# Gathers of 128, 127, 126 and 124 rows in turn, with the sync engine fetching the rows left over

## The chip, the core and the metric

The kernel runs on one core of a Trainium2 chip. The metric is the device time of one execution in microseconds (us). The core has TensorE (PE, matrix products), VectorE (DVE), ScalarE (ACT), GpSimd (POOL), and the sync engine (SP), which computes nothing: it issues transfers and handles registers. All transfers run on 16 shared DMA engines.

## The reference

2048 samples, each with 32 sparse fields. For every sample one row of 64 floats is looked up in each field's table, and the rows are combined:

```python
emb = tables[jnp.arange(F)[None, :], sparse]        # (2048, 32, 64), F = 32, V = 6250
Lz = einsum('bfe,dfe->bd', emb, Wz) + bz
inner = einsum('bie,bje->bij', emb, emb)
Lp_inner = einsum('bij,dij->bd', inner, Wpi) + bpi
s = emb.sum(axis=1); outer = s[:, :, None] * s[:, None, :]
Lp_outer = einsum('bij,dij->bd', outer, Wpo) + bpo
L1 = Lz + Lp_inner + Lp_outer + B1
h = tanh(concat([L1, dense]) @ W1 + b1); h = tanh(h @ W2 + b2); out = h @ W3 + b3
```

A lookup with a negative index counts from the table's end. The tables seen as one list have 200,000 rows of 256 bytes; 65,536 of them are read.

## The kernel before, in words

The batch is worked in 16 tiles of 128 samples. A tile needs 4096 rows of the tables, which stand in `emb[partition, parity, chunk, 64]`: 32 chunks of 128 rows, one row per partition, and two buffers (`parity`) that alternate between tiles. The chunks are taken in four quarters of 8.

- **POOL** (L176 to L201) gathers: one indirect transfer for each chunk (L180), with the 128 row numbers of that chunk in `row_no`. So 32 gathers a tile, 512 in all. Before a tile's gathers it waits for `row_no_ready`, which DVE posts when the tile two before has been read, and runs one small TENSOR_TENSOR (L189) as a gate.
- **PE** (`transposes`, L205) waits for the semaphore `gathered[parity][j]` of quarter j, which counts its 8 gathers, and transposes it. `grams` forms the inner products. Between the quarters of tile t, PE does the contractions of tile t-1: `contract_linear` (L236), `contract_inner` (L245), `contract_outer` (L254), then the small layers (L263 to L279). This order is written out in `step`.
- **DVE** copies the transposed quarter (`embT`, L381), sums over fields (L383), and after the fourth quarter writes `s_twice` (L396), which posts `s_ready`. In the step of tile t it forms `pairs` of tile t-1 (`form_pairs`, L402) right after the first quarter's copy, and waits there for `rot_loaded`. What stands behind it on DVE are the grams and quarters 1 to 3 of tile t, so PE waits for them too.
- **SP** loads indices, constants and weights in the prologue (L146 to L160, 15 transfers). Then, for each tile, it waits for `s_ready`, stores `s_twice` to a scratch in DRAM (L165), waits for that store, and loads it back twice, shifted, as `s_rot` (L171). That is what `form_pairs` waits for.

Of the kernel before, what the change touches and what calls it, by code (L numbers as in the profile page):

```python
# [6 lines left out]
ALU = mybir.AluOpType  # L7
ACT = mybir.ActivationFunctionType
F32 = mybir.dt.float32
I32 = mybir.dt.int32  # L10
AX_X = mybir.AxisListType.X

P = 128
NQ = 4
DMA_INC = 16


def build_rec(nc, sparse_t, dense_t, tables, wz_t, wpi_t, wpo_a, wpo_b, w1, w2, w3,
              bias_cols, b3, ident, field_base, out):
    F, V, E = tables.shape  # L20
    B = out.shape[0]
# [4 lines left out]
    NT = B // TB  # L26
    SPC = P // F
    CALLS = TB // SPC
    CQ = CALLS // NQ
# [7 lines left out]
    rows = tables.rearrange("f v e -> (f v) e")  # L37

    with ExitStack() as ctx:  # L39
        def sb(name, shape, dt=F32):  # L40
            return ctx.enter_context(nc.sbuf_tensor(name, shape, dt))
# [4 lines left out]
        def sem(name):  # L46
            return ctx.enter_context(nc.semaphore(name))
# [22 lines left out]
        from_end = sb("from_end", [P, NT * CALLS])  # L70
        rows_all = sb("rows_all", [P, NT * CALLS], I32)
        row_no = sb("row_no", [P, 2, CALLS], I32)
        pool_gate_in = sb("pool_gate_in", [P, 1], I32)
        pool_gate_out = sb("pool_gate_out", [P, 1], I32)

        emb = sb("emb", [P, 2, CALLS, E])
# [34 lines left out]
        mirror_in_psum = sem("mirror_in_psum")  # L111
        s_in_psum = sem("s_in_psum")
        row_no_ready = sem("row_no_ready")
        gate_cleared = sem("gate_cleared")
        gathered = [[sem(f"gathered{b}{j}") for j in range(NQ)] for b in range(2)]
        transposed = sem("transposed")
# [20 lines left out]
        def quarter(t, j):  # L137

            return t * NQ + (j + 1)
# [3 lines left out]
        @block.sync  # L143
        def _(sp):

            sp.dma_start(raw[:, 0:CALLS], sparse_t[:, 0:CALLS]).then_inc(raw_loaded, DMA_INC)  # L146
            sp.dma_start(base_sb[:], field_base).then_inc(base_loaded, DMA_INC)
            sp.dma_start(raw[:, CALLS:], sparse_t[:, CALLS:]).then_inc(raw_rest_loaded, DMA_INC)
            sp.dma_start(id_sb[:], ident).then_inc(id_loaded, DMA_INC)
            sp.dma_start(bias_sb[:], bias_cols).then_inc(bias_loaded, DMA_INC)  # L150
            sp.dma_start(wz_sb[:], wz_t).then_inc(wz_loaded, DMA_INC)
            sp.dma_start(wpi_sb[:], wpi_t).then_inc(wpi_loaded, DMA_INC)
            sp.dma_start(wpo_sb[:], wpo_a).then_inc(wpo_loaded, DMA_INC)
            sp.dma_start(wpo_mirror[:], wpo_b).then_inc(wpo_loaded, DMA_INC)
            sp.dma_start(w1_sb[:], w1[0:D1, :].rearrange("(c p) n -> p c n", p=P)).then_inc(mlp_loaded, DMA_INC)
            sp.dma_start(w1_dense[:], w1[D1:, :]).then_inc(mlp_loaded, DMA_INC)
            sp.dma_start(w2_sb[:], w2.rearrange("(c p) n -> p c n", p=P)).then_inc(mlp_loaded, DMA_INC)
            sp.dma_start(w3_sb[:], w3).then_inc(mlp_loaded, DMA_INC)
            sp.dma_start(dense_sb[:], dense_t).then_inc(mlp_loaded, DMA_INC)
            sp.dma_start(b3_sb[:], b3.rearrange("(a n) -> a n", a=1)).then_inc(mlp_loaded, DMA_INC)  # L160

            with sp.Fori(0, NT) as t:

                sp.wait_ge(s_ready, t + 1)
                sp.dma_start(s_dram, s_twice[:]).then_inc(s_stored, DMA_INC)  # L165
                sp.wait_ge(s_stored, (t + 1) * DMA_INC)
                for h in range(2):
                    chunks = NR - h
                    src = bass.AP(tensor=s_dram.tensor, offset=h * TB,
                                  ap=[[TB, E], [2 * TB, chunks], [1, TB]])  # L170
                    sp.dma_start(s_rot[h * E:(h + 1) * E, 0:chunks, :], src).then_inc(rot_loaded, DMA_INC)  # L171
            sp.wait_ge(y_ready, 1 + NT)
            sp.dma_start(out.rearrange("(a n) -> a n", a=1), y_sb[:]).then_inc(out_stored, DMA_INC)
            sp.wait_ge(out_stored, DMA_INC)

        @block.gpsimd  # L176
        def _(pool):
            def gather(parity):
                for c in range(CALLS):
                    nc.gpsimd.indirect_dma_start(  # L180
                        out=emb[:, parity, c, :], out_offset=None, in_=rows,
                        in_offset=bass.IndirectOffsetOnAxis(ap=row_no[:, parity, c:c + 1], axis=0),
                    ).then_inc(gathered[parity][c // CQ], DMA_INC)

            def gather_next(t, parity):


                pool.wait_ge(row_no_ready, t + 1)
                nc.gpsimd.tensor_tensor(pool_gate_out[:], pool_gate_in[:], pool_gate_in[:],  # L189
                                        ALU.add).then_inc(gate_cleared, 1)  # L190
                gather(parity)

            nc.gpsimd.memset(pool_gate_in[:], 0).then_inc(gate_cleared, 1)
            pool.wait_ge(gate_cleared, 1)
            pool.wait_ge(row_no_ready, 1)
            gather(0)
            pool.wait_ge(row_no_ready, 2)
            gather(1)
            with pool.Fori(0, NT // 2 - 1) as u:  # L199
                gather_next(u * 2 + 2, 0)  # L200
                gather_next(u * 2 + 3, 1)  # L201

        @block.tensor
        def _(pe):
            def transposes(t, parity, use, j):  # L205

                pe.wait_ge(gathered[parity][j], use * (CQ * DMA_INC))
                if not (isinstance(t, int) and t == 0 and j < 2):

                    pe.wait_ge(embT_ready, quarter(t, j - 2))  # L210
                for k in range(PQ):
                    c = j * CQ + 2 * k
                    mm = nc.tensor.transpose(ps_t[:, j % 2, k * P:(k + 1) * P],  # L213
                                             emb[:, parity, c:c + 2, :].rearrange("p c e -> p (c e)"), id_sb[:])
                mm.then_inc(transposed, 1)
# [68 lines left out]
            def step(t, parity, use):  # L284


                before = 1 - parity
                contract_linear(t - 1, before, 0, LIN1)
                transposes(t, parity, use, 0)
                contract_linear(t - 1, before, LIN1, LIN)  # L290
                grams(t, 0)
                contract_inner(t - 1, before, 0, INN1)
                transposes(t, parity, use, 1)
                contract_inner(t - 1, before, INN1, INN)
                grams(t, 1)
                contract_outer(t - 1, 0, OUT1)
                transposes(t, parity, use, 2)
                contract_outer(t - 1, OUT1, OUT)
                grams(t, 2)
                layer1(t - 1)  # L300
                transposes(t, parity, use, 3)
                layer2(t - 1)
                grams(t, 3)
                layer3(t - 1)
# [13 lines left out]
            t, parity = NT - 1, 1  # L318
# [18 lines left out]
        def _(dve):  # L337
# [9 lines left out]
            def number_rows(dst, lo, hi):  # L347
                return nc.vector.scalar_tensor_tensor(
                    out=dst, in0=bounded[:, lo:hi], scalar=base_sb[:, 0:1], in1=from_end[:, lo:hi],
                    op0=ALU.add, op1=ALU.add)  # L350
# [14 lines left out]
            number_rows(row_no[:, 1, :], CALLS, 2 * CALLS).then_inc(row_no_ready, 1)  # L365
            number_rows(rows_all[:, CALLS:], CALLS, NT * CALLS).then_inc(rows_step, 1)
            dve.wait_ge(rows_step, 5)

            dve.wait_ge(bias_loaded, DMA_INC)
            nc.vector.tensor_tensor(l1_half[:, 0, :], bias_sb[:, 0:DH], bias_sb[:, DH:2 * DH],  # L370
# [205 lines left out]
```

## Time and profile before

| what | value |
|---|---|
| time before, median of 2 runs | 681.75 us (681.26 to 682.24) |
| the profiled execution's own time | 684.39 us |
| its span in the trace | 682.6 us |
| PE busy | 526.0 us, 77% |
| POOL busy | 487.8 us, 71%, 531 instructions |
| ACT busy | 329.8 us, 48% |
| DVE busy | 295.1 us, 43% |
| mean granted TensorE clock | 0.899 |

The span is what the trace holds of the execution; about 1.8 us lie around it. Transfers are recorded by their issue, so an engine that only issues transfers shows as idle in the table of busy engines, apart from POOL, whose gathers are instructions of its own and are counted. SP has no line there. A "releaser" is what ended an engine's idle time.

### The profile page before, as it was taken

The page shows a single profiled execution, that of the slowest core. Times are in us where ns is not written, and L with a number is a line of the kernel's source. Part 1 is how long each engine was busy: PE and PEld are TensorE (multiplying, and loading weights), DVE is VectorE, ACT ScalarE, POOL GpSimd, SP SyncE. Part 2 cuts the span into 40 slices and gives each one's busy share as a digit, 9 for nine tenths or more (in the row PEclk, how much of TensorE's full clock was granted, in tenths as well). Part 3 has the DMA queues.
Part 4 walks back from the last instruction along what each step waited for, and adds up shares of the span by engine and source line. Part 5 has one row for each costly group of instructions (what it writes and reads, how often), then busy time and mean ns, then how long its engine had stood idle before and what let it go on. Part 6 is the DMA issues. An engine that isn't in the chain of part 4 may idle for free.

```text
span 682.6 us, 11306 instructions
## 1 busy us (share of the span) xinstructions
PE 526.0 (77%) x4192; PEld 480.5 (70%) x4192; DVE 295.1 (43%) x800; ACT 329.8 (48%) x858; POOL 487.8 (71%) x531
## 2 busy tenths in 40 slices
PE   0335969887796978688598878878798797878897
PEld 0225959786795868678597767767687696768786
DVE  1254536454353545344254434435543443543430
ACT  0453646554363555445356455445644454553530
POOL 5777777777777777777777777777777777777600
PEclk9999999698798979889888898969798897978978
DMA  8614151321415132141412315141141415115130
GB/s 311 229 30 92 27 94 28 66 55 25 94 27 92 27 66 53 27 92 27 93 26 59 61 27 93 26 94 25 34 87 25 94 25 94 27 29 92 26 68 0
DMA packets 55059, 43.83 MB, mean 64 GB/s; under 512 B 9700, under 2 KB 46324, under 8 KB 54516
## 3 DMA queue, kind: packets, MB, share of 16 engines
q1 hardware_dynamic: 38660, 26.84, 18.3%
q0 software_dynamic: 16384, 16.81, 10.8%
q8 instruction: 8, 0.13, 0.1%
q14 instruction: 7, 0.05, 0.0%
HBM read 42.56 MB, written 1.06 MB: 64 GB/s over the span
## 4 chain that ended last, share of the span: by engine, by line
POOL 71%; issue 23%; PE 4%; DMA 1%; ACT 1%; POOLq 0%; DVE 0%; SPq 0%; DVEq 0%
POOL emb L180 71%; PE ps_l L236 1%; PE ps_l L254 1%; PE ps_l L245 1%; POOL pool_gate_out L189 0%; ACT linT L465 0%; DMA emb<-tables,row_no 0%; DMA base_sb<-field_base 0%; PE ps_mlp L266 0%; PE ps_mlp L273 0%; PE ps_mlp L279 0%; PE ps_t L213 0%; POOLq L39 0%; POOLq L199 0%; PE ps_mlp L263 0%
## 5 line engine op out<-in xcount | busy, mean ns | idle before, releaser
L180 POOL DMA_INDIRECT emb<-tables,row_no x512 | 484.6, 947 | 157.3 <-issue 153.5
L465 ACT COPY linT<-embT 64x256 f32<-64x256 f32 x256 | 162.9, 636 | 281.9 <-DVE embT L381 279.7
L381 DVE COPY embT<-ps_t 128x512 f32<-128x512 f32 x64 | 44.3, 692 | 280.3 <-PE ps_t L213 280.3
L236 PE MATMUL ps_l<-linT,wz_sb 128*128 128x128 f32 x1024 | 150.2, 317 | 9.4 <-DVE wpo_sb L439 9.1
L236 PEld LDWEIGHTS ps_l<-linT,wz_sb 128*128 128x128 f32 x1024 | 146.1, 231 | 15.1 <-issue 15.1
L333 ACT COPY gram<-ps_g 32x64 f32<-32x64 f32 x512 | 136.5, 267 | 39.3 <-PE ps_g L225 33.0
L333 DVE COPY gram<-ps_g 32x64 f32<-32x64 f32 x512 | 135.6, 265 | 36.8 <-PE ps_g L225 30.7
L213 PE MATMUL ps_t<-id_sb,emb 128*128 128x128 f32 x256 | 48.7, 322 | 123.5 <-DMA emb<-tables,row_no 123.5
L254 PE MATMUL ps_l<-pairs,wpo_sb 128*128 128x128 f32 (+1 forms) x1088 | 138.6, 282 | 0.0
L254 PEld LDWEIGHTS ps_l<-pairs,wpo_sb 128*128 128x128 f32 (+1 forms) x1088 | 128.7, 193 | 7.6
L213 PEld LDWEIGHTS ps_t<-id_sb,emb 128*128 128x128 f32 x256 | 32.9, 161 | 131.7 <-DMA emb<-tables,row_no 73.4
L225 PE MATMUL ps_g<-embT 64*128 64x128 f32 x1024 | 93.9, 327 | 4.4 <-DVE embT L381 4.3
L225 PEld LDWEIGHTS ps_g<-embT 64*128 64x128 f32 x1024 | 80.0, 226 | 13.5 <-DVE embT L381 10.2
L245 PE MATMUL ps_l<-gram,wpi_sb 128*128 128x128 f32 x512 | 63.8, 278 | 0.0
L245 PEld LDWEIGHTS ps_l<-gram,wpi_sb 128*128 128x128 f32 x512 | 59.5, 192 | 1.8
L383 DVE TENSOR_REDUCE s_half<-embT 128x16 f32<-128x512 f32 x64 | 43.9, 686 | 2.2
L402 DVE TENSOR_TENSOR pairs<-s_rot,ps_mlp 128x2048 f32<-128x2048 f32 x16 | 36.4, 2278 | 6.8 <-DMA s_rot<-s_scratch 6.8
L410 DVE TENSOR_SCALAR l<-ps_l,l_bias 128x128 f32<-128x128 f32 x32 | 9.7, 346 | 47.1 <-PE ps_l L254 47.1
L266 PE MATMUL ps_mlp<-l,w_sb 128*128 128x128 f32 x128 | 22.8, 300 | 0.0
L475 ACT ACTIVATE h<-ps_mlp,bias_sb 128x128 f32<-128x128 f32 x32 | 10.0, 364 | 22.3 <-PE ps_mlp L266 21.9
L279 PE MATMUL ps_mlp<-h,w_sb 128*1 128x128 f32 x32 | 8.1, 348 | 15.2 <-ACT h L480 15.2
L266 PEld LDWEIGHTS ps_mlp<-l,w_sb 128*128 128x128 f32 x128 | 16.7, 190 | 3.9
(30 smaller groups left out, 109.4 us busy)
## 6 DMA issues: line engine op xcount, KB each, us to landing
s_rot<-s_scratch SPq DMA_DIRECT2D x16, 544.0 KB, 5.4
emb<-tables,row_no POOLq DMA_INDIRECT x512, 2.4
s_rot<-s_scratch SPq DMA_DIRECT2D x16, 512.0 KB, 7.7
wpo_sb<-wpo_a SPq DMA_DIRECT2D x1, 2176.0 KB, 16.6
wpo_mirror<-wpo_b SPq DMA_DIRECT2D x1, 2176.0 KB, 22.0
wz_sb<-wz_t SPq DMA_DIRECT2D x1, 2048.0 KB, 8.7
wpi_sb<-wpi_t SPq DMA_DIRECT2D x1, 1024.0 KB, 10.9
s_scratch<-s_twice SPq DMA_DIRECT2D x16, 64.0 KB
```

What stands on the lines that cost most here:

```text
L180: nc.gpsimd.indirect_dma_start(out=emb[:, parity, c, :], out_offset=None, in_=rows, in_offset=bass.IndirectOffsetOnAxis(ap=row_no[:, parit ...
L213: mm = nc.tensor.transpose(ps_t[:, j % 2, k * P:(k + 1) * P], emb[:, parity, c:c + 2, :].rearrange("p c e -> p (c e)"), id_sb[:])
L225: mm = nc.tensor.matmul(ps_g[:, j % 2, h * PQ + k, :], x, x, start=True, stop=True)
L236: nc.tensor.matmul(ps_l1[:, d, :], wz_sb[:, f, d * P:(d + 1) * P], linT[:, parity, f, :], start=(i == 0), stop=False)
L245: nc.tensor.matmul(ps_l1[:, d, :], wpi_sb[:, j, d * P:(d + 1) * P], gram[:, parity, j, :], start=False, stop=False)
L254: mm = nc.tensor.matmul(ps_l1[:, d, :], wpo_sb[0:k, c, d * P:(d + 1) * P], pairs[0:k, c, :], start=False, stop=(i == DH * NR - 1))
L266: mm = nc.tensor.matmul(ps_mlp[:, m, :], w1_sb[:, k, m * P:(m + 1) * P], l1[:, k, :], start=False, stop=(k == DH - 1))
L333: last = copy(dst, src)
L381: nc.vector.tensor_copy(embT[:, j, :], ps_t[:, j % 2, :]).then_inc(embT_ready, 1)
L383: nc.vector.reduce_sum(s_half[:, j, :], embT[:, j, :].rearrange("p (s f) -> p s f", f=F), AX_X).then_inc(sum_ready, 1)
L402: nc.vector.tensor_tensor(pairs[:, 0:NR - 1, :], s_rot[:, 0:NR - 1, :], ps_s.unsqueeze(1).to_broadcast([P, NR - 1, TB]), ALU.mult)
L465: last = nc.scalar.copy(linT[g * E:(g + 1) * E, parity, :, c0:c0 + SQ], src)
```

## The change

In each group of four chunks POOL now gathers 128, 127, 126 and 124 rows. The 0, 1, 2 and 4 rows left over (the last partitions of the chunk) are fetched by SP, one transfer of 1 x 64 floats for each row: 7 for four chunks, 14 for a quarter, 56 for a tile, 896 in all. SP gets the row numbers from a table `sp_rows` in SBUF that DVE computes in the prologue, with four more instructions on one partition, from two more small loads of SP. SP reads up to 16 of them at a time into registers (TENSOR_LOAD), multiplies one into an address, and issues the transfer. PE waits for a second semaphore, `sp_gathered`, for each quarter. The count of gathers, 32 a tile, stays.

```diff
+SP_LOAD = 16
+POOL_ROWS = [128, 127, 126, 124] * 8
+SP_PLACES = [(c, p) for c, n in enumerate(POOL_ROWS) for p in range(n, P)]
+SP_ROWS = len(SP_PLACES)
...
+            sp.dma_start(sp_raw[:], sparse_sp).then_inc(sp_index_loaded, DMA_INC)
+            sp.dma_start(sp_base[:], base_sp).then_inc(sp_index_loaded, DMA_INC)
...
-            with sp.Fori(0, NT) as t:
-
+            def fetch_rows(t, parity):
+                for k in range(0, SP_ROWS, SP_LOAD):
+                    n = min(SP_LOAD, SP_ROWS - k)
+                    _, row = nc.values_load_multi_w_load_instructions(
+                        sp_rows[0:1, bass.ds(t, 1), k:k + n].rearrange("p a n -> p (a n)"),
+                        engines=[mybir.EngineType.SP], min_val=0, max_val=F * V - 1,
+                        skip_runtime_bounds_check_because="DVE bounds every row number to its field's rows")
+                    for i in range(n):
+                        c, p = SP_PLACES[k + i]
+                        sp.dma_start(emb[p:p + 1, parity, c, :],
+                                     rows[bass.ds(row[i], 1), :]).then_inc(sp_gathered[parity][c // CQ], DMA_INC)
+
+            def send_sums(t):
                 sp.wait_ge(s_ready, t + 1)
                 sp.dma_start(s_dram, s_twice[:]).then_inc(s_stored, DMA_INC)
...
+            sp.wait_ge(sp_rows_step, 4)
+            fetch_rows(0, 0)
+            fetch_rows(1, 1)
+            with sp.Fori(0, NT // 2 - 1) as u:
+                send_sums(u * 2)
+                fetch_rows(u * 2 + 2, 0)
+                send_sums(u * 2 + 1)
+                fetch_rows(u * 2 + 3, 1)
+            send_sums(NT - 2)
+            send_sums(NT - 1)
...
                 for c in range(CALLS):
+                    n = POOL_ROWS[c]
                     nc.gpsimd.indirect_dma_start(
-                        out=emb[:, parity, c, :], out_offset=None, in_=rows,
-                        in_offset=bass.IndirectOffsetOnAxis(ap=row_no[:, parity, c:c + 1], axis=0),
+                        out=emb[0:n, parity, c, :], out_offset=None, in_=rows,
+                        in_offset=bass.IndirectOffsetOnAxis(ap=row_no[0:n, parity, c:c + 1], axis=0),
                     ).then_inc(gathered[parity][c // CQ], DMA_INC)
...
                 pe.wait_ge(gathered[parity][j], use * (CQ * DMA_INC))
+                if sp_in_quarter[j]:
+                    pe.wait_ge(sp_gathered[parity][j], use * (sp_in_quarter[j] * DMA_INC))
...
+            dve.wait_ge(sp_index_loaded, 2 * DMA_INC)
+            nc.vector.tensor_scalar(sp_bounded[:], sp_raw[:], float(-V), float(V - 1),
+                                    ALU.max, ALU.min).then_inc(sp_rows_step, 1)
```

On SP, in the loop over the tiles, the order before is this (L165 the store of the sums, L171 the two loads of them):

```order
L165 DMA s_scratch<-s_twice 128x128 [waits s_ready]
L166 REGISTER_ALU
L171 DMA s_rot<-s_scratch 64x17x128 [waits s_stored]
L171 DMA s_rot<-s_scratch 64x16x128
L162 REGISTER_ALU
```

After the change, the same place in the loop, with the first of the rows that follow the sums (L180 loads 16 row numbers into registers; the ISA instruction of L186 forms the address):

```order
L191 DMA s_scratch<-s_twice 128x128 [waits s_ready]
L192 REGISTER_ALU
L197 DMA s_rot<-s_scratch 64x17x128 [waits s_stored]
L197 DMA s_rot<-s_scratch 64x16x128
L180 ISA
L180 TENSOR_LOAD sp_rows
L186 ISA
L186 DMA emb<-tables 1x64
```

The last two rows then stand 56 times, with a load of registers before the 1st, 17th, 33rd and 49th, before the next tile's store of its sums comes. In the prologue that whole block of 56 stands twice ahead of the first store of sums.

On POOL, the gathers of a tile after the gate, which were 32 rows alike of 128x64, now read:

```order
L227 TENSOR_TENSOR pool_gate_out<-pool_gate_in 128x1 [waits row_no_ready]
L218 DMA emb<-tables,row_no 128x64
L218 DMA emb<-tables,row_no 127x64
L218 DMA emb<-tables,row_no 126x64
L218 DMA emb<-tables,row_no 124x64
L218 DMA emb<-tables,row_no 128x64
```

Nothing moved on POOL; only the partitions that each gather covers changed.

## Rows read from the trace of the kernel before

**Rows 1.** The page: busy time, share of the span and count of POOL and PE.
```profile
PE 526.0 (77%) x4192; PEld 480.5 (70%) x4192; DVE 295.1 (43%) x800; ACT 329.8 (48%) x858; POOL 487.8 (71%) x531
```
**Rows 2.** The page: the chain that ended last, by engine.
```profile
POOL 71%; issue 23%; PE 4%; DMA 1%; ACT 1%; POOLq 0%; DVE 0%; SPq 0%; DVEq 0%
```
**Rows 3.** The page's groups: busy, mean ns of one, then idle before and its releaser.
```profile
L180 POOL DMA_INDIRECT emb<-tables,row_no x512 | 484.6, 947 | 157.3 <-issue 153.5
```
**Rows 4.** The tile emb: gather durations (ns, min/median/max) and time to landing.
```profile
L180 POOL DMA_INDIRECT emb<-tables,row_no x512: 941/947/1213, 4.5 to 645.5; - x171
...
DMA to landing us min/median/max: 2.2/2.4/7.6
```
**Rows 5.** POOL's timeline around the gate of one tile: start, duration, idle before.
```profile
324.38 0.94 POOL L180 DMA_INDIRECT emb<-tables,row_no  x1 [0.30 <-issue]
325.41 0.21 POOL L189 TENSOR_TENSOR pool_gate_out<-pool_gate_in 128x1 int32<-128x1 int32 x1
325.77 0.96 POOL L180 DMA_INDIRECT emb<-tables,row_no  x1 [0.15 <-issue]
327.04 0.95 POOL L180 DMA_INDIRECT emb<-tables,row_no  x1 [0.30 <-issue]
```
**Rows 6.** Waits: engine and line, waited for, us in total, times, longest.
```profile
PE ps_t L213 <- DMA emb<-tables,row_no: 123.5, 42, 20.9
```
**Rows 7.** Timeline around the last gather of the kernel.
```profile
645.53 0.94 POOL L180 DMA_INDIRECT emb<-tables,row_no  x1 [0.30 <-issue]
648.00 1.11 PE L213 MATMUL ps_t<-id_sb,emb 128*128 128x128 f32 x4 [2.67 <-DMA emb<-tables,row_no]
```
**Rows 8.** SP's issues, prologue and first tile: start, duration of the issue.
```profile
2.11 0.43 SPq L149 DMA_DIRECT2D id_sb<-ident  x1
2.58 0.43 SPq L150 DMA_DIRECT2D bias_sb<-bias_cols  x1
...
7.59 1.42 SPq L159 DMA_DIRECT2D dense_sb<-dense_t  x1
9.05 0.67 SPq L160 DMA_DIRECT2D b_sb<-b  x1
49.53 0.36 SPq L165 DMA_DIRECT2D s_scratch<-s_twice  x1
```
**Rows 9.** SP's issues at the end, the last two tiles.
```profile
611.23 0.32 SPq L165 DMA_DIRECT2D s_scratch<-s_twice  x1
613.20 1.31 SPq L171 DMA_DIRECT2D s_rot<-s_scratch  x2
651.43 0.33 SPq L165 DMA_DIRECT2D s_scratch<-s_twice  x1
652.98 1.30 SPq L171 DMA_DIRECT2D s_rot<-s_scratch  x2
680.81 0.26 SPq L173 DMA_DIRECT2D out<-y_sb  x1
```
**Rows 10.** SP's own waits: what it waited for, us in total, times, longest.
```profile
SPq L165 <- DVE s_twice L396: 590.5, 16, 39.6
SPq L171 <- DMA s_scratch<-s_twice: 20.6, 16, 1.6
```
**Rows 11.** Line L171: its landing times, s_rot.
```profile
DMA to landing us min/median/max: 5.2/6.6/8.4
```
**Rows 12.** DVE's timeline: pairs and sums of one tile, pairs of the last but one.
```profile
343.35 2.28 DVE L402 TENSOR_TENSOR pairs<-s_rot,ps_mlp 128x2048 f32<-128x2048 f32 x1
...
369.06 0.90 DVE L396 COPY s_twice<-s_half 64x64 f32<-64x64 f32 x4
...
624.65 2.28 DVE L402 TENSOR_TENSOR pairs<-s_rot,ps_mlp 128x2048 f32<-128x2048 f32 x1
```
**Rows 13.** Stretches: length, busy us (count) of each engine, clock, DMA share, GB/s.
```profile
10.00:20.00 10.00, 0.00 (x0) 0.00 (x0) 0.00 (x0) 0.00 (x0) 7.56 (x9) 1.00 1.01 401
20.00:30.00 10.00, 3.21 (x21) 2.55 (x21) 3.45 (x10) 4.59 (x12) 7.56 (x9) 1.00 0.81 267
30.00:40.00 10.00, 6.34 (x40) 4.95 (x40) 4.84 (x12) 6.68 (x16) 7.56 (x9) 1.00 0.11 26
325.00:365.00 40.00, 33.07 (x262) 30.56 (x262) 18.17 (x49) 19.74 (x52) 30.30 (x34) 0.87 0.26 54
```

More of the change, by code:

```diff
@@ L15, with build_rec @@
 DMA_INC = 16
-def build_rec(nc, sparse_t, dense_t, tables, wz_t, wpi_t, wpo_a, wpo_b, w1, w2, w3,
+SP_LOAD = 16
+POOL_ROWS = [128, 127, 126, 124] * 8
+SP_PLACES = [(c, p) for c, n in enumerate(POOL_ROWS) for p in range(n, P)]
+SP_ROWS = len(SP_PLACES)
+def build_rec(nc, sparse_t, sparse_sp, base_sp, dense_t, tables, wz_t, wpi_t, wpo_a, wpo_b, w1, w2, w3,
               bias_cols, b3, ident, field_base, out):
@@ L72, in build_rec @@
         row_no = sb("row_no", [P, 2, CALLS], I32)
+        sp_raw = sb("sp_raw", [1, NT, SP_ROWS], I32)
+        sp_base = sb("sp_base", [1, SP_ROWS])
+        sp_bounded = sb("sp_bounded", [1, NT, SP_ROWS])
+        sp_from_end = sb("sp_from_end", [1, NT, SP_ROWS])
+        sp_rows = sb("sp_rows", [1, NT, SP_ROWS], I32)
         pool_gate_in = sb("pool_gate_in", [P, 1], I32)
@@ L113, in build_rec @@
         row_no_ready = sem("row_no_ready")
+        sp_index_loaded = sem("sp_index_loaded")
+        sp_rows_step = sem("sp_rows_step")
+        sp_gathered = [[sem(f"sp_gathered{b}{j}") for j in range(NQ)] for b in range(2)]
+        sp_in_quarter = [sum(c // CQ == j for c, _ in SP_PLACES) for j in range(NQ)]
         gate_cleared = sem("gate_cleared")
@@ L367, in _ @@
             dve.wait_ge(rows_step, 5)
+            dve.wait_ge(sp_index_loaded, 2 * DMA_INC)
+            nc.vector.tensor_scalar(sp_bounded[:], sp_raw[:], float(-V), float(V - 1),
+                                    ALU.max, ALU.min).then_inc(sp_rows_step, 1)
+            dve.wait_ge(sp_rows_step, 1)
+            nc.vector.tensor_scalar(sp_from_end[:], sp_bounded[:], 0.0, float(V),
+                                    ALU.is_lt, ALU.mult).then_inc(sp_rows_step, 1)
+            nc.vector.tensor_tensor(sp_bounded[:], sp_bounded[:],
+                                    sp_base[:].unsqueeze(1).to_broadcast([1, NT, SP_ROWS]),
+                                    ALU.add).then_inc(sp_rows_step, 1)
+            dve.wait_ge(sp_rows_step, 3)
+            nc.vector.tensor_tensor(sp_rows[:], sp_bounded[:], sp_from_end[:], ALU.add).then_inc(sp_rows_step, 1)
             dve.wait_ge(bias_loaded, DMA_INC)
@@ L561 @@
     bias_cols = np.concatenate([columns(a[n]) for n in ("bz", "bpi", "bpo", "B1", "b1", "b2")], axis=1)
+    per_tile = sparse.reshape(P, B // P, -1)
+    sp_c, sp_p = (np.array(x) for x in zip(*SP_PLACES))
     arrays = {
-        "sparse_t": sparse, "dense_t": a["dense"].T, "tables": a["tables"], "wz_t": wz, "wpi_t": wpi,
+        "sparse_t": sparse, "sparse_sp": per_tile[sp_p, :, sp_c].T.reshape(1, B // P, SP_ROWS),
+        "base_sp": (sp_p % F * V).astype(np.float32).reshape(1, SP_ROWS),
+        "dense_t": a["dense"].T, "tables": a["tables"], "wz_t": wz, "wpi_t": wpi,
         "wpo_a": wpo_a, "wpo_b": wpo_b, "w1": a["w1"], "w2": a["w2"], "w3": a["w3"],
```

## The prediction, made before the changed kernel was run

> **What bounds the kernel now.** I read the page first: PE is busy longest [rows 1], but the chain that ended last is POOL with 71% and "issue" with 23% [rows 2]. Its groups say what that is: 512 gathers of 947 ns, and 157.3 us of idle before them that nothing released [rows 3]. So a gather costs POOL 484.6/512 = 0.95 us plus 0.30 us, and POOL's timeline shows them back to back at 1.25 us, with about 0.15 us more at the gate of a tile [rows 5]. A tile takes 32 x 1.25 = 40 us, and 16 tiles take it from 4.5 to 646.5 us [rows 4, 7]. The waits agree: PE stood 123.5 us before the gathers' landings [rows 6], and in a tile's 40 us it is busy 33 [rows 13]. Behind the last gather stand 36 us of landing, transposes and the last contractions, which no gather shortens.
>
> SP is nearly idle: of 682.6 us it waits 590.5 for the sums [rows 10]. Each tile it spends 3.3 us on them, from the store at 611.23 to the end of the second load's issue at 614.51 [rows 9].
>
> **What POOL gains.** Rows gathered per tile fall from 4096 to 4040. If all 947 ns went by rows, one row would cost 7.4 ns, so 56 rows give 0.41 us a tile and 6.6 us in all. If a gather of this size is fixed in cost, the gain is 0. All 512 gathers of before have one size, so no row tells. The 0.30 us of issue stays, 512 times. I take the middle, 3.3 us, with 0 to 6.6 as its bounds. Even the best is 1.0%.
>
> **What SP pays.** F is the time of one tile's 56 rows: 56 x (transfer issue + gap + register instruction with its gap) + 4 register loads. The gap between issues is 0.04 us (2.11 + 0.43 to 2.58 [rows 8]); for the register instruction, which no row here shows, I take two such gaps, 0.08. For the issue of a one-partition transfer the nearest rows are 0.26 us (`out`, from SBUF, queue quiet) and 0.67 us (`b_sb`, into SBUF, behind the weights); a 128-partition store is 0.32 to 0.36, a 128-partition load 0.43 [rows 8, 9]. I take 0.33, near the quiet one-row end, since in the loop nothing stands in the queue. A register load appears nowhere. It must fetch from memory and come back: below, one gap, 0.04; above, a transfer's landing, 2.4 us [rows 4]; I take 1.2, the time between the store's issue end and the next issue, which holds a full round trip (651.76 to 652.98 [rows 9]).
>
> - Middle: 56 x 0.45 + 4 x 1.2 = 30 us.
> - Low: 56 x 0.38 + 4 x 0.04 = 21 us.
> - High: 56 x 0.79 + 4 x 2.4 = 54 us.
>
> The Trainium skill, "DMA: Bandwidth & Descriptors", Latency and other measured facts, puts the floor of such a register load at about 600 ns; by it the four are 2.4 us and F would be 27.6. The skill's "Runtime: NRT & Kernel Launch", Instruction fetch mechanics, speaks against the change: about 200 ns for each register even in bulk. By it 56 registers are an estimated 11.2 us, F would be 36.4 and the end 704 by the rule below. No run so far shows either.
>
> **When F decides.** SP starts fetching at 9.7 us plus two more loads of 0.47, so 10.7. It fetches twice, then alternates sums (3.3 us) and rows. The last fetch ends at 10.7 + 16F + 14 x 3.3 = 57 + 16F, and only then come the sums of tile 14. From their store's issue to the landing of `s_rot` it is 2.6 + 6.6 = 9.2 us [rows 9, 11]. DVE forms these pairs at 624.65 [rows 12], some 618 if POOL gains its most. So the SP path is hidden while 57 + 16F + 9.2 is under 618: **F under 34.5 us**. At F = 30 the last fetch would end at 537, were it never to wait; in truth SP falls back to waiting for the sums, as F + 3.3 = 33 is under the tile's 40. Above 34.5 the end follows SP: last fetch + 9.2 + pairs to sums of the last tile (343.35 to 369.99, less the 2 us for which PE waits there for a gather: 24.5) + 31.2 from its store at 651.43 to the end, which makes **122 + 16F**. Each 0.1 us on one row's price moves F by 5.6 us and the end by 90.
>
> **The start.** The first rows are queued behind the weights, which keep the DMA engines full until about 30 us [rows 13]. So the first transposes come near 31 instead of 21 us, and the sums of tile 0 are sent only after both fetches, near 71 instead of 49.5. DVE stands in `form_pairs` of tile 0, and behind it quarters 1 to 3 of tile 1, until about 80; their gathers end at 85 anyway. POOL needs the release of tile 1's buffer only at 125. PE has 7 us a tile to catch up, so I cost this at nothing. The cover is gone if F passes 37, where rule 122 + 16F governs already. The four DVE instructions stand in DVE's idle prologue. PE's second wait costs a gap of 0.04 us in 64 places, on an engine that waits there anyway; at the last quarter it is nothing that the measurement can tell. The fetched rows are there a tile early.
>
> The sum against the profiled execution: 684.39 - 3.3 = 681.1; that execution was 2.6 us above the median of the runs, so against the median 681.75 - 3.3 = **678.5 us**.
>
> **Rivals.**
> 1. *SP becomes the bound* (slower). Place: `send_sums` stands behind 56 fetches on SP, so `s_rot` comes late and DVE stands in `form_pairs`. Price 122 + 16F once F passes 34.5: with an issue of 0.43 as the loads have, and loads of registers at 1.2, F = 56 x 0.55 + 4.8 = 35.6 and the end is 692; with 2.4 for the register loads F = 40.4 and 768; at the high end 986. For it: three of the five rows of issues are 0.36 or more, and a register address may add to them. Against: the one-partition transfer in a quiet queue took 0.26. By 2% slower is meant 695, F = 35.8. Chance 0.34, most of it between 700 and 800.
> 2. *Counts that don't divide among the 16 DMA engines cost POOL more* (slower). 384 of 512 gathers change their count. Price from the spread of rows 4: at 1213 ns, the longest seen, they cost 384 x 0.266 = 102 us and the end is 784; it decides above 36 ns each. For it: only that no odd count was ever seen here. Against: a count of rows is all that changes. Chance 0.09. The Trainium skill, "DMA: Bandwidth & Descriptors", Why a DMA increments its semaphore by 16 and not by 1, says a transfer uses the largest number of engines up to 16 that divides its rows: 16, 1, 14 and 4 here. No trace so far shows such a count. By that rule the transfer of a 127-row gather would land later, under the two gathers of 1.25 us that follow it in its group, so it would change the landing and not POOL's time.
> 3. *The same irregularity makes a gather cheaper than by its rows*, as fewer engines are to be addressed: 384 gathers at 947 - 60 save 23 us, end 659. Chance 0.08.
> 4. *No effect on POOL and SP hidden*: 681.8. It lies in my forecast's own range, 674 to 683.
>
> **How the numbers follow.** Forecast with rival 4: 0.46. Rival 1: 0.34, rival 2: 0.09, rival 3: 0.08; small mishaps of a per cent 0.03. A measurement tells about 2% from no change. Faster by over 2%: 0.08. Within: 0.46 plus 0.03, rounded to 0.49. Slower: 0.43. The likeliest one's own range is 674 to 684. For 8 in 10 the range must take in most of rival 1: up to 770 (F = 40.5), which leaves 0.12 above, and down to 668, which leaves 0.08 below.
>
> **What would show it.** POOL's gathers still back to back, means between 930 and 947 ns by count. SP's issues of `emb<-tables` near 0.33 us, one row every 0.45, a tile's 56 in about 30 us, and SP still waiting for the sums, some 6 us a tile. `form_pairs` not waiting beyond the first tile. I am wrong if SP's wait for the sums has gone and DVE's pairs wait for `s_rot` in every tile (rival 1), or if POOL's mean moved by over 36 ns.

## The result, and the profile after

The change makes the kernel slower: 941.32 us (940.84 to 941.8, 2 runs) against 681.75, a ratio of 1.381 with a 95% interval of 1.375 to 1.387. The prediction was 678.5 us with a range up to 770. The profiled execution has a span of 940.0 us where it had 682.6, so 257.4 us more.

The page of the kernel after: busy time, the chain that ended last, the costliest group, and the DMA queues.

```profile
PE 583.8 (62%) x4192; PEld 533.6 (57%) x4192; DVE 301.1 (32%) x804; ACT 329.7 (35%) x858; POOL 744.5 (79%) x531
...
q0 software_dynamic: 32768, 17.76, 22.2%
...
POOL 79%; issue 16%; PE 3%; DMA 1%; ACT 0%; POOLq 0%; DVE 0%; SPq 0%; DVEq 0%
...
L218 POOL DMA_INDIRECT emb<-tables,row_no x512 | 741.3, 1448 | 157.4 <-issue 153.7
```

Against [rows 1] to [rows 3] POOL has moved most: 512 gathers now keep it 741.3 us where they kept it 484.6. That is 256.7 of the 257.4 us. The idle time before them stayed (157.4 for 157.3), and so did the chain, which is POOL's. PE is busy 57.8 us longer for the same 4192 matmuls, at a mean granted clock of 0.807 instead of 0.899. That doesn't make PE the bound: it waits for landings of gathers for 286.5 us in all, where it waited 123.5 [rows 6]. Queue q0 holds POOL's gathers: 32,768 packets, where the page of before had half as many:

```profile
q0 software_dynamic: 16384, 16.81, 10.8%
```

POOL's timeline in the kernel after, five gathers in a row. The counts are 128, 127, 126, 124 and 128 rows:

```profile
300.21 0.96 POOL L218 DMA_INDIRECT emb<-tables,row_no  x1 [0.30 <-issue]
301.48 2.54 POOL L218 DMA_INDIRECT emb<-tables,row_no  x1 [0.30 <-issue]
304.32 0.98 POOL L218 DMA_INDIRECT emb<-tables,row_no  x1 [0.30 <-issue]
305.61 1.29 POOL L218 DMA_INDIRECT emb<-tables,row_no  x1 [0.30 <-issue]
307.20 0.97 POOL L218 DMA_INDIRECT emb<-tables,row_no  x1 [0.30 <-issue]
```

[Rows 5] had 0.95 for each. A gather with one row less takes 1.6 us more, one with two rows less nearly nothing more, one with four rows less 0.34 more. It repeats through the trace: the medians of the four counts are 967, 2539, 979 and 1295 ns. Four in turn now cost 5.78 us of POOL instead of 3.79, and 1.99 x 128 groups is 255 us.

SP's own waits in the kernel after:

```profile
SPq L191 <- DVE s_twice L448: 325.1, 15, 51.9
SPq L197 <- DMA s_scratch<-s_twice: 34.7, 16, 2.6
```

SP still waits 325 us for the sums, as the prediction wanted, but now behind a POOL that takes 56 us a tile.

Four numbers suggest a rule. Let k be the largest number up to 16 that divides the row count n, as in the prediction's rival 2: it is 16, 1, 14 and 4. Then n/k is 8, 127, 9 and 31, and a line of 842 ns + 13.1 ns x n/k gives 947, 2506, 960 and 1248. Measured are 947 (128 rows in the kernel before; 967 here), 2539, 979 and 1295. With two constants for four numbers the line is a guess so far. The rest tests this (theory A) against its rivals: SP's 896 small transfers disturb POOL (B), SP's path is the bound (C), any irregular count takes a slow way (D), the number of DMA engines itself sets the time (E).

### The profile page after: what moved, and what is told of

It is laid out like the page before. It is cut to its first block, busy times and chain, and to the rows that moved or that the text cites. A ratio compares the mean times of both kernels' runs of the same rounds, so it can differ in the third digit from the quotient of the medians.

```text
span 940.0 us, 14109 instructions
## 1 busy us (share of the span) xinstructions
PE 583.8 (62%) x4192; PEld 533.6 (57%) x4192; DVE 301.1 (32%) x804; ACT 329.7 (35%) x858; POOL 744.5 (79%) x531
## 3 DMA queue, kind: packets, MB, share of 16 engines
q0 software_dynamic: 32768, 17.76, 22.2%
## 4 chain that ended last, share of the span: by engine, by line
POOL 79%; issue 16%; PE 3%; DMA 1%; ACT 0%; POOLq 0%; DVE 0%; SPq 0%; DVEq 0%
POOL emb L218 79%; PE ps_l L276 1%; PE ps_l L294 1%; PE ps_l L285 0%; DMA emb<-tables,row_no 0%; POOL pool_gate_out L227 0%; ACT linT L517 0%; DMA base_sb<-field_base 0%; PE ps_mlp L306 0%; PE ps_mlp L313 0%; PE ps_mlp L319 0%; PE ps_t L253 0%; POOLq L43 0%; POOLq L237 0%; PE ps_mlp L303 0%
## 5 line engine op out<-in xcount | busy, mean ns | idle before, releaser
L218 POOL DMA_INDIRECT emb<-tables,row_no x512 | 741.3, 1448 | 157.4 <-issue 153.7
L253 PE MATMUL ps_t<-id_sb,emb 128*128 128x128 f32 x256 | 64.5, 399 | 323.2 <-DMA emb<-tables,row_no 286.5
L253 PEld LDWEIGHTS ps_t<-id_sb,emb 128*128 128x128 f32 x256 | 41.4, 199 | 335.1 <-DMA emb<-tables,row_no 218.0
L276 PE MATMUL ps_l<-linT,wz_sb 128*128 128x128 f32 x1024 | 162.2, 333 | 9.6 <-DVE wpo_sb L491 9.2
L276 PEld LDWEIGHTS ps_l<-linT,wz_sb 128*128 128x128 f32 x1024 | 158.9, 248 | 15.3 <-issue 15.3
L294 PE MATMUL ps_l<-pairs,wpo_sb 128*128 128x128 f32 (+1 forms) x1088 | 160.3, 311 | 0.0
L294 PEld LDWEIGHTS ps_l<-pairs,wpo_sb 128*128 128x128 f32 (+1 forms) x1088 | 151.7, 222 | 7.6
L285 PE MATMUL ps_l<-gram,wpi_sb 128*128 128x128 f32 x512 | 66.3, 285 | 0.0
L285 PEld LDWEIGHTS ps_l<-gram,wpi_sb 128*128 128x128 f32 x512 | 62.1, 198 | 1.8
L313 PE MATMUL ps_mlp<-h,w_sb 128*128 128x128 f32 x64 | 17.1, 422 | 0.7 <-ACT h L527 0.7
```

Source lines behind the costliest of these rows:

```text
L218: nc.gpsimd.indirect_dma_start(out=emb[0:n, parity, c, :], out_offset=None, in_=rows, in_offset=bass.IndirectOffsetOnAxis(ap=row_no[0:n, p ...
L276: nc.tensor.matmul(ps_l1[:, d, :], wz_sb[:, f, d * P:(d + 1) * P], linT[:, parity, f, :], start=(i == 0), stop=False)
L285: nc.tensor.matmul(ps_l1[:, d, :], wpi_sb[:, j, d * P:(d + 1) * P], gram[:, parity, j, :], start=False, stop=False)
L294: mm = nc.tensor.matmul(ps_l1[:, d, :], wpo_sb[0:k, c, d * P:(d + 1) * P], pairs[0:k, c, :], start=False, stop=(i == DH * NR - 1))
```

## Experiments

### The fetches without the counts

```diff
-                    n = POOL_ROWS[c]
+                    n = P
...
-                        sp.dma_start(emb[p:p + 1, parity, c, :],
+                        sp.dma_start(side[p:p + 1, parity, c, :],
```

> The new fetches of SP without the new counts: POOL gathers 128 rows each time as before, and SP's 56 rows of a tile go into a spare tile that nothing reads; PE still waits for them. Theory A (a gather's time on POOL is set by n/k, where k is the largest number up to 16 that divides its n rows: 842 ns + 13.1 ns x n/k, fitted to the four counts of the changed kernel) says the fetches cost nothing: POOL's gathers stay at 947 ns, a tile's 56 fetches take about 28 us (56 x 0.41 + 4 x 1.3), and the time is 682 to 685 us. Theory B (896 small transfers of SP disturb POOL or the DMA engines) says gathers longer than 947 ns and a time well above 700. Theory C (SP's own path is the bound once POOL is quick again) says F above 34.5 us and an end of 122 + 16F, over 700.

Measured: 683.65 us, ratio 1.0011 (1.0001 to 1.002). POOL and SP in this run, by the page's group, by the timeline of one tile on SP, by the line of the register loads (ns, min/median/max), and by SP's waits:

```profile
L219 POOL DMA_INDIRECT emb<-tables,row_no x512 | 485.1, 948 | 157.3 <-issue 153.6
```
```profile
331.27 0.36 SPq L192 DMA_DIRECT2D s_scratch<-s_twice  x1
332.85 1.33 SPq L198 DMA_DIRECT2D s_rot<-s_scratch  x2
335.82 26.88 SPq L187 DMA_DIRECT2D side<-tables  x56
```
```profile
L181 SPq TENSOR_LOAD <-sp_rows x64: 684/1144/1329, 10.6 to 598.8; - x64
```
```profile
SPq L192 <- DVE s_twice L449: 115.2, 13, 37.5
```

POOL is as before to 0.1%, and the time is above the kernel before by about 1 us, so B falls. From the end of the second sums load (334.18) to the last fetch (362.70) are 28.5 us for a tile's 56 rows, and SP waits another 115 us for sums over the run. It is not the bound even at POOL's old pace, so C falls for 56 rows.

### The counts without the fetches

```diff
+POOL_ROWS = [128, 127, 126, 124] * 8
...
+                    n = POOL_ROWS[c]
...
-                        out=emb[:, parity, c, :], out_offset=None, in_=rows,
-                        in_offset=bass.IndirectOffsetOnAxis(ap=row_no[:, parity, c:c + 1], axis=0),
+                        out=emb[0:n, parity, c, :], out_offset=None, in_=rows,
+                        in_offset=bass.IndirectOffsetOnAxis(ap=row_no[0:n, parity, c:c + 1], axis=0),
```

> The new counts without SP's fetches: the kernel before with gathers of 128, 127, 126 and 124 rows in turn; the rows left over are not fetched at all and stay at the zeros that DVE writes once at the start, so that part of the lookup is left out. Theory A says the whole loss is here: gathers of about 947, 2535, 979 and 1295 ns, and 935 to 945 us. Theory B says 947 ns or less for each and about 680 us.

Measured: 941.25 us, ratio 1.379 (1.377 to 1.382), and on the page

```profile
L183 POOL DMA_INDIRECT emb<-tables,row_no x512 | 740.3, 1446 | 159.5 <-issue 153.7
```

The whole loss stands here, with SP fetching no row at all.

### The same 56 rows taken off POOL in regular counts

```diff
-POOL_ROWS = [128, 127, 126, 124] * 8
+POOL_ROWS = ([128] * 7 + [112]) * 3 + [128] * 7 + [120]
```

> The change with the same 56 rows a tile fetched by SP, but cut from POOL in counts that divide well: in each quarter seven gathers of 128 rows and one of 112 (in the last quarter one of 120). Nothing is left out. Theory A says n/k is 8 or 7 throughout, gathers take 947 and 934 ns, SP stays hidden at 28 us a tile, and the time is 680 to 684 us, the kernel before to within half a per cent. If any count other than 128 were slow, 4 of 32 gathers at 1.3 to 2.5 us would add 20 to 100 us. If rows themselves were what POOL pays for (7.4 ns each), 675.

Measured: 684.42 us, ratio 1.0024 (1.0011 to 1.0037). Group and queue:

```profile
q0 software_dynamic: 16384, 16.58, 12.1%
...
L218 POOL DMA_INDIRECT emb<-tables,row_no x512 | 485.7, 949 | 157.5 <-issue 153.8
```

POOL gathers as many rows as in the changed kernel, and SP fetches as many. Only the counts differ: 257 us are gone, and q0 is back at 16,384 packets. Taking rows off a gather gains nothing either: the time is 1.9 us above the kernel before. The 48 gathers of 112 rows take 928 ns in the median and the 16 of 120 rows 989, where those of 128 take 944, so the savings and the losses cancel.

### Thirty-two counts in one run

```diff
+POOL_ROWS = [128, 112, 96, 80, 64, 48, 32, 16, 120, 105, 126, 98, 117, 104, 108, 121,
+             110, 119, 114, 125, 115, 124, 116, 123, 122, 127, 113, 97, 61, 31, 17, 9]
...
```

The rest is as in the run of the counts without the fetches; the other rows are left out of the lookup.

> A measurement of the count alone: the 32 gathers of a tile take 128, 112, 96, 80, 64, 48, 32, 16, 120, 105, 126, 98, 117, 104, 108, 121, 110, 119, 114, 125, 115, 124, 116, 123, 122, 127, 113, 97, 61, 31, 17 and 9 rows, in this order; the other rows are left out (zeros). Theory A (842 + 13.1 n/k): 947, 934, 921, 908, 894, 881, 868, 855 for the multiples of 16; 947 (120), 960 (126), 986 (121), 1065 (119), 1170 (125), 1248 (124), 1641 (122), 2506 (127), 2322 (113), 2113 (97), 1641 (61), 1248 (31), 1065 (17), 855 (9); 37.5 us busy a tile, 47.3 with the issues, so a span near 756 + 36 = 792 us. Theory D (any count that is not a multiple of 16 takes a slow way of its own, by rows): 120, 105, 117 and 104 would be slow too. Theory E (the number k of DMA engines itself, not the rows of each, sets the time): 127, 61, 31 and 17 would all take about 2.5 us.

Measured in one run: 813.36 us, a span of 811.5 for the 792 expected. POOL's timeline, from the 115-row gather to the last one of a tile (9 rows); then, after the gate, which is left out, the 128 rows of the next tile:

```profile
321.65 1.17 POOL L183 DMA_INDIRECT emb<-tables,row_no  x1 [0.30 <-issue]
323.12 1.31 POOL L183 DMA_INDIRECT emb<-tables,row_no  x1 [0.30 <-issue]
324.74 1.27 POOL L183 DMA_INDIRECT emb<-tables,row_no  x1 [0.30 <-issue]
326.31 1.41 POOL L183 DMA_INDIRECT emb<-tables,row_no  x1 [0.30 <-issue]
328.03 1.68 POOL L183 DMA_INDIRECT emb<-tables,row_no  x1 [0.30 <-issue]
330.01 2.55 POOL L183 DMA_INDIRECT emb<-tables,row_no  x1 [0.30 <-issue]
332.87 2.36 POOL L183 DMA_INDIRECT emb<-tables,row_no  x1 [0.30 <-issue]
335.53 2.15 POOL L183 DMA_INDIRECT emb<-tables,row_no  x1 [0.30 <-issue]
337.99 1.67 POOL L183 DMA_INDIRECT emb<-tables,row_no  x1 [0.30 <-issue]
339.96 1.26 POOL L183 DMA_INDIRECT emb<-tables,row_no  x1 [0.31 <-issue]
341.53 1.08 POOL L183 DMA_INDIRECT emb<-tables,row_no  x1 [0.30 <-issue]
342.92 0.88 POOL L183 DMA_INDIRECT emb<-tables,row_no  x1 [0.31 <-issue]
...
344.18 1.00 POOL L183 DMA_INDIRECT emb<-tables,row_no  x1 [0.16 <-issue]
```

Medians over the tiles for 13 of the counts, beside the line:

| rows | k | n/k | measured ns | line ns |
|---|---|---|---|---|
| 112 | 16 | 7 | 941 | 934 |
| 64 | 16 | 4 | 910 | 894 |
| 16 | 16 | 1 | 857 | 855 |
| 120 | 15 | 8 | 990 | 947 |
| 117 | 13 | 9 | 980 | 960 |
| 121 | 11 | 11 | 1019 | 986 |
| 119 | 7 | 17 | 1099 | 1065 |
| 17 | 1 | 17 | 1081 | 1065 |
| 124 | 4 | 31 | 1311 | 1248 |
| 31 | 1 | 31 | 1262 | 1248 |
| 122 | 2 | 61 | 1682 | 1641 |
| 61 | 1 | 61 | 1667 | 1641 |
| 127 | 1 | 127 | 2548 | 2506 |

The pairs with one n/k tell it apart: 17 and 119 rows cost within 2%, 61 and 122 within 1%, 31 and 124 within 4%. D falls: 117 or 104 rows are as good as 126. E falls: with k = 1 a gather takes 1.08 or 2.55 us, by its rows. The line is 0 to 5% low in the table, most for counts that aren't multiples of 16. The 128-row gather of this run, which follows the 9-row one and the gate, took 1002 ns, where the line has 947. In sum the gathers kept POOL 38.4 us a tile where the line has 37.5. That is 13.5 of the 19.5 us by which the forecast of the span was short.

### Rows of half the bytes

```diff
-    rows = tables.rearrange("f v e -> (f v) e")
+    rows = tables.rearrange("f v (h e) -> (f v h) e", h=2)
...
-                        out=emb[0:n, parity, c, :], out_offset=None, in_=rows,
+                        out=emb[0:n, parity, c, 0:E // 2], out_offset=None, in_=rows,
...
```

> Gathers of 128, 127, 126 and 124 rows in turn without SP's fetches, but each row is 128 bytes instead of 256 (the table seen as 400,000 half rows; half of the lookup's data and the rows left over are left out). It asks what the 13 ns for each row of n/k are. Theory A1 (POOL writes transfer descriptors for all DMA engines, as many for each as the busiest has, and pays for the writing): bytes don't matter, 947, 2535, 979 and 1295 ns stay within 2%. Theory A2 (POOL has to wait until the one DMA engine has moved the rows: in the changed kernel eight packets of 4 KB or less at about 0.3 us make 2.4 us, close to the 2.54 us): the 127-row gather falls clearly, to 1.3 to 2 us.

Measured in one run: 940.67 us. Four gathers in turn, from 128 rows on, and the queue:

```profile
301.42 0.97 POOL L183 DMA_INDIRECT emb<-tables,row_no  x1 [0.30 <-issue]
302.69 2.54 POOL L183 DMA_INDIRECT emb<-tables,row_no  x1 [0.30 <-issue]
305.53 0.97 POOL L183 DMA_INDIRECT emb<-tables,row_no  x1 [0.30 <-issue]
306.81 1.29 POOL L183 DMA_INDIRECT emb<-tables,row_no  x1 [0.30 <-issue]
```
```profile
q0 software_dynamic: 22528, 9.48, 20.3%
```

The bytes nearly halve (17.76 to 9.48 MB) and no gather changes. So POOL doesn't wait for the bytes of the one loaded engine (A2).

What it pays for can be seen in the changed kernel's packet records, counted by size. Beside the rows, and beside 8,192 packets of 4 bytes that the kernel before has too, there are 14,976 packets of 64 bytes, 3,456 of 60 and 256 of 36. A group of four gathers has thus 117, 27 and 2 of them. Filler elements of 4 bytes explain this to the last one. For 127 rows on one engine, each of the 15 others gets 127 fillers (seven packets of 16 and one of 15: 105 and 15 packets). For 124 rows on 4 engines, each of 12 gets 31 (12 of 64 bytes, 12 of 60). For 126 rows on 14 engines, 2 get 9 (36 bytes). By this count every one of the 16 engines gets n/k elements, real or filler, so a gather of 127 rows makes 2032 of them, one of 128 makes 128. The records don't name the engine of a packet; that the fillers are spread so is inferred from their numbers.

The same records say when the packets move. The four kinds of gather have 32, 144, 32 and 48 packets, those of 4 bytes included. When a 127-row gather ended on POOL, exactly as many q0 packets had started as the gathers before it have in all, in 117 of 128 cases; in the other 11 it was fewer. After all of those earlier ones, the next packet came 0.66 us or more behind the gather's end, 0.69 in the median. So no element of a gather is moved while POOL is at it, and the 13 ns for each step of 16 aren't a wait for the engines to move that gather's elements. That POOL spends them on writing the elements' entries fits both findings, but no run shows it directly.

### One irregular count at a time

The edit to the changed kernel is the list alone: `[128, 127, 128, 128] * 8`, `[128, 128, 126, 128] * 8`, `[128, 128, 128, 124] * 8`.

> The change with its 127-row gathers alone: POOL gathers 128, 127, 128, 128 rows in turn, SP fetches the 8 rows a tile left over. Theory A: 128 gathers at 2539 instead of 947 ns, 204 us, so about 886 us. If the number of different counts or SP's fetches mattered instead, under 720.

> The change with its 126-row gathers alone: 128, 128, 126, 128 rows in turn, SP fetches 16 rows a tile. Theory A (n/k = 9): 128 gathers at 979 instead of 947 ns, 4 us, so about 687 us. It is nearly as irregular a count as 127.

> The change with its 124-row gathers alone: 128, 128, 128, 124 rows in turn, SP fetches 32 rows a tile. Theory A (n/k = 31): 128 gathers at 1295 instead of 947 ns, 45 us, so about 727 us. Together with the runs of 127 and 126 alone the three should add up to the 259 us of the whole change (204 + 4 + 45 = 253).

Measured, beside a kernel before of 683.23: 890.66 us (ratio 1.305, 1.298 to 1.311), 691.15 (1.0125, 1.008 to 1.017) and 729.55 (1.069, 1.063 to 1.075). That is 207.4, 7.9 and 46.3 us, together 261.6 for the 259.6 of the whole change. The kernel before ran three times beside them, between 681.03 and 683.58, so each difference can be off by a us or two. Four fifths of it are the 127s. The 126s cost twice the 4 us expected, and the timeline of their run shows why. Four gathers, the third of 126 rows and the fourth of 128:

```profile
299.31 0.94 POOL L218 DMA_INDIRECT emb<-tables,row_no  x1 [0.30 <-issue]
300.55 0.95 POOL L218 DMA_INDIRECT emb<-tables,row_no  x1 [0.30 <-issue]
301.81 0.98 POOL L218 DMA_INDIRECT emb<-tables,row_no  x1 [0.30 <-issue]
303.10 0.97 POOL L218 DMA_INDIRECT emb<-tables,row_no  x1 [0.30 <-issue]
```

The 128-row gather behind the 126-row one takes 973 ns in the median instead of 945, and the 126-row gather 981; (36 + 28) x 128 is 8.2 us.

### Twice the rows for SP

```diff
-POOL_ROWS = [128, 127, 126, 124] * 8
+POOL_ROWS = ([128] * 6 + [112] * 2) * 3 + [128] * 7 + [112]
```

> Regular counts, but twice the rows for SP: 112 a tile (in each quarter two gathers of 112 rows and six of 128, in the last one of 112 and seven of 128). POOL's gathers stay at 930 to 947 ns. It tests the rule of the prediction for SP as the bound, 122 + 16F. With what SP showed (0.41 us a row, 1.1 us for a load of 16 registers) F is 112 x 0.41 + 7 x 1.1 = 54 us, over the 34.5 from which SP decides: about 986 us, DVE's pairs waiting for s_rot in every tile and SP no longer waiting for the sums. If the rule is wrong and the fetches run beside everything, 680 to 690.

Measured: 1039.14 us for the 986 expected, ratio 1.524 (1.520 to 1.528). The chain, DVE's group of the pairs, and a tile on SP:

```profile
SPq 66%; issue 24%; PE 4%; DMA 3%; DVE 1%; ACT 0%; DVEq 0%
...
L454 DVE TENSOR_TENSOR pairs<-s_rot,ps_mlp 128x2048 f32<-128x2048 f32 x16 | 36.6, 2287 | 441.9 <-DMA s_rot<-s_scratch 441.9
```
```profile
552.12 0.36 SPq L191 DMA_DIRECT2D s_scratch<-s_twice  x1
553.70 1.34 SPq L197 DMA_DIRECT2D s_rot<-s_scratch  x2
556.68 54.60 SPq L186 DMA_DIRECT2D emb<-tables  x112
614.05 0.36 SPq L191 DMA_DIRECT2D s_scratch<-s_twice  x1
```

This is the prediction's first rival: DVE's pairs wait for `s_rot` in all 16 tiles, SP is the chain, POOL's gathers stay at 948 ns. F is 56.2 us here (555.04 to 611.28), and 122 + 16F gives 1021, 2% under the measured time. The rest stands in the last row: the last fetch ends at 611.28 and the next store begins at 614.05, 2.8 us later, though SP waits for nothing there. Such a gap of 2.7 to 3.0 us comes six times, 17.0 us together, each between two rounds of SP's loop; inside a round of two tiles the gap is 0.05 us, as at 552.1. With them the rule gives 1038 for a span of 1037.1.

### A use of it: one gather less

```diff
-            def gather(parity):
-                for c in range(CALLS):
+            def gather(parity, calls=CALLS):
+                for c in range(calls):
...
-                gather_next(u * 2 + 2, 0)
+                gather_next(u * 2 + 2, 0, CALLS - 1)
...
+                fetch_rows(u * 2 + 2, 0, 0)
                 send_sums(u * 2 + 1)
-                fetch_rows(u * 2 + 3, 1)
+                fetch_rows(u * 2 + 2, 0, 1)
...
```

The third argument says which 64 of the last chunk's 128 rows are fetched.

> A use of what the runs showed: a gather costs 1.25 us whatever its rows, and SP has room for 64 rows a tile (64 x 0.41 + 4 x 1.1 = 31 us, 34 with the sums, under 40). So in the seven tiles 2, 4, ..., 14 POOL makes 31 gathers of 128 rows instead of 32, and SP fetches the last chunk's 128 rows, 64 after the sums of tile t-2 and 64 after those of t-1. Nothing is left out. Theory A: 7 x 1.25 = 8.8 us less, about 673 to 675 us, 1.2% under the kernel before. If SP's fetches come late for the last quarter, PE waits there for them and the time is above 690.

Measured: 675.99 us against 681.4, ratio 0.9917 (0.9900 to 0.9933). It is 5.4 us faster than the kernel before, 0.8%, where 8.8 us were expected. POOL's last gather begins at 639.03 instead of 645.53 [rows 7], so 6.5 us earlier, not 8.8. The start accounts for the missing 2.3. DVE and POOL there, from the timeline of this run:

```profile
6.10 1.47 POOL L216 DMA_INDIRECT emb<-tables,row_no  x1 [0.30 <-issue]
6.23 1.22 DVE L412 TENSOR_SCALAR sp_bounded<-sp_raw 1x2048 f32<-1x2048 int32 x1
7.47 1.22 DVE L415 TENSOR_SCALAR sp_from_end<-sp_bounded 1x2048 f32<-1x2048 f32 x1
7.87 1.64 POOL L216 DMA_INDIRECT emb<-tables,row_no  x1 [0.30 <-issue]
8.62 2.27 DVE L417 TENSOR_TENSOR sp_bounded<-sp_bounded,sp_base 1x2048 f32<-1x2048 f32 x1
9.82 1.89 POOL L216 DMA_INDIRECT emb<-tables,row_no  x1 [0.30 <-issue]
...
12.02 2.01 POOL L216 DMA_INDIRECT emb<-tables,row_no  x1 [0.30 <-issue]
```

While DVE forms the table of row numbers on one partition, four gathers take 1.5 to 2.0 us, 3.2 us more than four at 0.95. The next run shortens that table:

```diff
+        SPT = NT // 2 - 1
...
-        sp_rows = sb("sp_rows", [1, NT, SP_ROWS], I32)
+        sp_rows = sb("sp_rows", [1, SPT, SP_ROWS], I32)
...
```

> The kernel with one gather less in seven tiles, with DVE's table of row numbers for SP cut from 2048 to the 896 numbers that are used (seven tiles of 128). In its trace POOL's second to fifth gathers took 1.47, 1.64, 1.89 and 2.01 us while DVE worked on that table, 3.2 us more than four at 0.95. If those stretch because DVE works beside them, the four instructions take less than half the time, and about 1.8 us of the 3.2 come back: about 674 us where the longer table has 676. If the stretched gathers come from something else at the start, no change.

> The kernel with one gather less in seven tiles again, on the same chip as the shorter table, so that the two can be compared: 676 us, 0.8% under the kernel before.

Measured beside a kernel before of 682.71: 675.62 us (ratio 0.990, 0.988 to 0.992) with the shorter table and 676.55 (0.9914, 0.9895 to 0.9933) with the longer. The stretched gather and the last gather with the shorter table, then the last one with the longer:

```profile
8.57 1.81 POOL L217 DMA_INDIRECT emb<-tables,row_no  x1 [0.30 <-issue]
...
638.00 0.95 POOL L217 DMA_INDIRECT emb<-tables,row_no  x1 [0.30 <-issue]
```
```profile
638.89 0.94 POOL L216 DMA_INDIRECT emb<-tables,row_no  x1 [0.30 <-issue]
```

With the shorter table only one early gather is stretched, to 1.81 us, and the last gather begins 0.9 us earlier. That is half of the 1.8 us expected, and the two ratios' intervals overlap: the traces show the stretching, the times don't tell the two kernels apart. The other runs agree on the table's part in it. With 896 numbers one of the early gathers took 1.8 us in the fetches alone and in the regular counts too; with 1792, in the run with twice the rows, four took 1.3 to 1.7; in the kernel before, which has no table, none of the early ones after the first took more than 0.95. But DVE's being at work isn't enough: with the shorter table two gathers beside its instructions, at 6.05 and 7.30 us, took 0.95 and 0.96. What it takes stays open.

## Why the prediction was wrong

- **What bounds the kernel**: right. POOL's gathers, back to back with 0.30 us between, were the bound before and are it after. With POOL's time changed by 256.7 us the span moved by 257.4.
- **What POOL gains** is the step that failed. It took a gather's time to lie between "all by rows" and "fixed", a gain of 0 to 6.6 us, with no loss possible. Rows are not the variable. The time goes by n/k, the rows for each of k engines, and the term was +256.7 us instead of -3.3. All gathers of before had 128 rows, n/k = 8. The prediction said that no row tells, yet gave bounds as if a count could only matter by its size.
- **Rival 2** had the right place and cause and was given 0.09, with nothing for it but that no odd count had been seen. Its price was wrong too. It took the longest gather seen, 1213 ns, for each of 384; the three counts took 2539, 979 and 1295. The 1213 was the kernel's very first gather and no measure of a count. The rule it cites, from the Trainium skill, "DMA: Bandwidth & Descriptors", Why a DMA increments its semaphore by 16 and not by 1, gave k = 16, 1, 14 and 4. The packet records agree to the last filler. The prediction concluded from the rule that only the landing would change. It gave no reason why POOL's own part would not: with 0.95 us of a gather spent on POOL itself, an uneven split had to be asked about there.
- **What SP pays**: right in the sum, off in the terms, whose errors partly cancelled. F was 28.5 us for the 30 predicted. A fetch's issue took 0.228 us (0.33 taken), the rest of a row 0.18 (0.12 taken), a load of 16 registers 1.14 (1.2). The Trainium skill, "Runtime: NRT & Kernel Launch", Instruction fetch mechanics, has about 200 ns for each register. The trace doesn't agree for these loads out of SBUF: 16 registers took 1.14 us, some 71 ns each, so the estimate of F = 36.4 was too high. The floor of 600 ns that the prediction cites was kept: the shortest load took 684 ns.
- **When F decides**: right at the two places tried. At 28.5 the fetches are hidden (683.65). At 56.2 the rule gave 1021 for a span of 1037.1; what it left out were the turns of SP's loop. The border of 34.5 itself was not tried.
- **The start**: right in kind. In the run with the fetches alone the first transposes came at 32.3 us for the 31 predicted and the first store of sums at 74.1 for 71 (36.7 and 78.7 in the changed kernel). The whole run is 1.1 us above the kernel before, so next to nothing of it reached the end.
- **The chances**: slower had 0.43, but 0.34 of it for SP as the bound, and the range ended at 770. The rival that came true had no ceiling from any row.

## What to carry to other kernels

Keep the row count of an indirect gather a multiple of 16, or let it divide well by a number near 16; check n/k before any cut in rows. On POOL a gather here cost about 0.84 us, plus 13 ns for each step of n/k, plus 0.30 of issue. With a multiple of 16 the middle part is 0.1 us at most, so only dropping whole gathers helps, and rows can be handed to an idle SP at about 0.5 us each while its own path stays under the tile's time. When all instances of an operation have one size in the trace, its cost at another size is unbounded above: price the odd size as a risk, with a measurement of its own first.

## What the hardware showed that was not expected

- A gather with one row less took 2.54 us instead of 0.95, and made fillers for the 15 engines without rows.
- A gather of 128 rows behind an irregular one took 12 to 28 ns longer (957 to 973 for 945). Why is open.
- SP issued a one-row fetch in 0.23 us in the quiet, but some took up to 1.6 us near the start, where the weights were queued ahead: the line's maximum in the changed kernel is 1562 ns.
- Four of POOL's gathers took 1.5 to 2.0 us while DVE worked through 2048 numbers on a single partition.
- A turn of SP's loop cost 2.8 us between two rounds, in which SP waited for nothing that the profile shows.
